# Seven products in place of eight for the queries of heads 4 to 31 of a transformer layer on eight cores

**Profiler page.** The page is one execution under the profiler, slowest core; times in us unless marked ns, Lnnn a source line. Parts: engine busy times, 40 slices in busy tenths (PEclk is TensorE's granted clock), DMA queues, the critical chain, the costliest instruction groups (busy, mean ns, idle before and its releaser), DMA issues.

```text
span 1880.8 us, 31480 instructions; the slowest of 8 cores (1877.9 to 1880.8 us)
## 1 busy us (share of the span) xinstructions
PE 1836.1 (98%) x11208; PEld 929.4 (49%) x11208; DVE 622.7 (33%) x1406; ACT 690.2 (37%) x1027; POOL 137.3 (7%) x269
## 2 busy tenths in 40 slices
PE   6999999999999999999999999999999999999996
PEld 2444455555555555555544444444555444444453
DVE  0497633333333333333310011111863022221067
ACT  2453566666666666666610011111671000000034
POOL 2110100000000000000010000000011001010000
PEclk9999999999999999999999999999999999999998
DMA  9996183333333343333395544453797555555426
GB/s 149 167 149 99 19 128 57 58 59 57 60 64 60 62 65 59 58 57 57 45 159 79 79 75 75 76 79 78 204 178 110 82 82 75 84 75 77 62 113 246
DMA packets 82501, 169.98 MB, mean 90 GB/s; under 512 B 41136, under 2 KB 43824, under 8 KB 82352
## 3 DMA queue, kind: packets, MB, share of 16 engines
q0 software_dynamic: 37008, 125.91, 43.5%
q1 hardware_dynamic: 9504, 33.66, 5.4%
q10 hardware_dynamic: 35840, 8.40, 2.5%
HBM read 268.66 MB, written 16.78 MB: 152 GB/s over the span
## 4 chain that ended last, share of the span: by engine, by line
PE 93%; DMA 3%; ACTq 1%; issue 1%; ACT 1%; DVE 0%; DVEq 0%; POOLq 0%
PE ps L532 46%; PE ps L395 23%; PE ps L480 7%; PE ps L457 6%; PE ps L349 5%; DMA RING<-wkv 2%; DMA XO<-xt 1%; ACTq L758 1%; PE ps L594 1%; PE ps L551 1%; PE ps L432 1%; PE ps L610 1%; PE ps L424 1%; PE ps L622 1%; PE ps L407 1%
## 5 line engine op out<-in xcount | busy, mean ns | idle before, releaser
L395 PE MATMUL ps<-XO,RING 128*128 128x512 bf16 x2048 | 540.4, 379 | 0.0
L785 ACT ACTIVATE PRB<-ps,ST 128x512 bf16<-128x512 f32 (+2 forms) x640 | 408.2, 643 | 249.0 <-PE ps L457 234.7
L532 PE MATMUL ps<-RING,X3T 128*128 128x512 bf16 x2048 | 457.0, 379 | 0.0
L532 PE MATMUL ps<-RING,AT 128*128 128x512 bf16 x1992 | 433.9, 379 | 0.3 <-issue 0.3
L532 PEld LDWEIGHTS ps<-RING,X3T 128*128 128x128 bf16 x2048 | 198.9, 98 | 233.4
L532 PEld LDWEIGHTS ps<-RING,AT 128*128 128x128 bf16 x1992 | 193.9, 98 | 229.9 <-issue 0.5
L395 PEld LDWEIGHTS ps<-XO,RING 128*128 128x128 bf16 x2048 | 193.2, 98 | 155.9 <-issue 7.6
L480 PEld LDWEIGHTS ps<-KV,PRB 128*128 128x128 bf16 x2304 | 183.2, 98 | 150.2 <-issue 1.7
L480 PE MATMUL ps<-KV,PRB 128*128 128x129 bf16 x2304 | 236.2, 221 | 0.8 <-DVE ON L1058 0.5
L457 PE MATMUL ps<-QT,KV 128*128 128x512 bf16 (+3 forms) x768 | 229.2, 326 | 4.9 <-ACT PRB L785 4.1
L812 ACT ACTIVATE AU<-ps 128x512 bf16<-128x512 f32 x64 | 38.2, 597 | 352.9 <-PE ps L532 352.9
(11 more groups left out here) (144 smaller groups left out, 1088.4 us busy)
## 6 DMA issues: line engine op xcount, KB each, us to landing
RING<-wq POOLq DMA_DIRECT2D x64, 512.0 KB, 6.2
RING<-wo POOLq DMA_DIRECT2D x64, 512.0 KB, 5.9
RING<-wb POOLq DMA_DIRECT2D x64, 512.0 KB, 6.0
out<-OUT SPq DMA_DIRECT2D x17, 512.0 KB, 3.7
XT<-xt POOLq DMA_DIRECT2D x16, 512.0 KB, 24.9
STG<-xq SPq DMA_DIRECT2D x16, 512.0 KB, 6.3
XQR<-xq SPq DMA_DIRECT2D x16, 512.0 KB, 5.4
XO<-xt POOLq DMA_DIRECT2D x15, 512.0 KB, 25.8
```

The costliest lines, as they stand in the source:

```text
L395: ins = e.matmul(out=self.bk(banks[half]), lhsT=self.RING[:, col:col + 128], rhs=self.XO[:, 16384 * half + 512 * ic:16384 * half + 512 * ( ...
L532: ins = e.matmul(out=self.bk(b), lhsT=A[:, a:a + 128], rhs=self.RING[:, off + 512 * c:off + 512 * (c + 1)], start=(start and c == 0), stop ...
L785: e.activation(out=self.PRB[:, pb:pb + tot], in_=self.bk(J % 2, 0, tot), func=AF.Exp, bias=self.st(24 + h % 3), scale=ISQ).then_inc(self.s ...
```

**Timings so far.**

- time, median of 3 (lowest to highest): 1882.82 us (1882.69 to 1882.88)
- the profiled execution: its own time, span of its slowest core: 1882.37 us, 1880.8 us
- spans of the eight cores: 1877.9 to 1880.8 us
- TensorE matmul busy: 1836.1 us (98%), 11208 matmuls
- ScalarE, VectorE, GpSimd busy: 690.2 us (37%), 622.7 us (33%), 137.3 us (7%)
- DMA, mean: 90 GB/s
- granted TensorE clock, by core: 0.995 to 0.997

**Reference program.**

```python
# attn(h): grouped heads, low-rank keys and values, causal softmax
q = (h @ Wq.T)                                   # 4096 -> 4096
k_cmp, v_cmp = split([h @ Wk_down.T, h @ Wv_down.T per head])   # 4096 -> 256 each
k, v = k_cmp @ Wk_up.T, v_cmp @ Wv_up.T          # 256 -> 1024 each, each used by 4 heads
attn = softmax(causal(q @ k.T / sqrt(128))) @ v
return attn @ Wo.T
# ffn(h): h @ W_base.T + b_base, and 2 of 8 experts of rank 16 by a softmax router
x = x + layernorm(attn(layernorm(x)))
x = x + layernorm(ffn(layernorm(x)))
```

**Patch.** For heads 4 to 31, two heads (4 + 2p and 5 + 2p), two halves of the 4,096 inputs and two halves of the own tokens made 8 products of 16 matmuls. Now seven products of 16 matmuls are formed from sums and differences of the weight blocks (five per pair, on VectorE, bf16) and of the token blocks (five, once, on VectorE). ScalarE copies three products out of PSUM, and VectorE combines all seven into the queries in eight operations. The factor `RSTD` is put into the tokens beforehand, on GpSimd for one half and VectorE for the other. The queries of head 2 are formed ahead of the loop; those of head 3 in heads 0 and 1. The token sums lie where keys and values of other groups lay: those of four groups go to DRAM and come back, and the turned output of heads 0 to 23 goes to DRAM and is loaded again towards the end. In the last two heads 84 matmuls of the projection are issued in place of 56. The core of the diff:

```diff
-KEYS = [w < 2 or (w - 1 < 28 and (w - 1) % 4 in (1, 2)) for w in range(32)]
+KEYS = [w <= 2 or (w % 2 == 1 and w <= 27) for w in range(32)]
...
+SLOTS = (2, 3, 0, 7, 4, 5, 6, 1, 8, 9, 10, 11)
+ROWS = (4, 5, 2, 3, 0, 1, 6, 7)
+T1W, T2W = 6, 7
+NP = 14
...
+def raw_slot(p, k):
+    return (4 * p + k) % 6
...
+def wave_units(h):
+    return (2, 8, 10) if h == 1 or h % 2 == 0 else (11, 14, 16)
...
+        self.kvs_h = nc.dram_tensor("kvs", [4, 128, KVS], BF16).ap()
+        self.ats_h = nc.dram_tensor("ats", [24, 128, 1024], BF16).ap()
...
+    def kv_place(self, g):
+        return (self.KVD, 0) if g in (3, 7) else (self.KV, KV0 + KVS * {0: 7, 1: 6, 2: 5, 4: 6, 5: 5, 6: 7}[g])
...
+    def x_part(self, i, c, n):
+        odd, half = divmod(i, 2)
+        return AP(self.XO, 16384 * half + 512 * (2 * c + odd), [[32768, 128], [1024, n], [1, 512]])
+    def x_sum(self, i, c, n):
+        return AP(self.XS, 8192 * i + 512 * c, [[24576, 128], [512, n], [1, 512]])
+    def w_half(self, slot, f):
+        return self.RING[:, 2048 * slot + 1024 * f:2048 * slot + 1024 * (f + 1)]
...
+    def at_place(self, h, b0, nb):
+        if h < 24:
+            return AP(self.ATS, 1024 * (h % 2) + 128 * b0, [[2048, 128], [128, nb], [1, 128]])
+        return AP(self.AT, 1024 * h + 128 * b0, [[32768, 128], [128, nb], [1, 128]])
...
+    def scale_x(self, e, half, k):
+        x = AP(self.XO, 16384 * half + 2048 * k, [[32768, 128], [512, 4], [1, 512]])
+        e.tensor_tensor(out=x, in0=x, in1=AP(self.RSTD, 512 * half, [[1024, 128], [0, 4], [1, 512]]),
+                        op=ALU.mult).then_inc(self.s_nrm[half], 1)
...
+        for m in range(4 * NP):
+            if m < 6:
+                e.wait_ge(self.s_unit, m + 1)
+            else:
+                p, k = divmod(m - 6, 4)
+                e.wait_ge(self.s_m, 7 * p + (2, 5, 3, 7)[k])
+                if k in (0, 2):
+                    e.wait_ge(self.s_w, 5 * p + (5, 0, 4)[k])
+            self.load_raw(e, m)
...
+        for i in range(4):
+            at = place_up(4 + i)
+            e.dma_start(out=self.kvs_h[i], in_=self.KV[:, at:at + KVS]).then_inc(self.l_sp[i], 16)
+        e.dma_start(out=self.KVD[:], in_=self.KV[:, place_up(3):place_up(3) + KVS]).then_inc(self.l_kv[3], 16)
+        for h in range(24):
+            if h in (3, 7, 11, 15):
+                g = {3: 6, 7: 4, 11: 5, 15: 7}[h]
+                t, off = self.kv_place(g)
+                e.wait_ge(self.l_sp[g - 4], 16)
+                e.wait_ge(self.s_pv, NU * (h + 1))
+                e.dma_start(out=t[:, off:off + KVS], in_=self.kvs_h[g - 4]).then_inc(self.l_kv[g], 16)
+            for n in range(3):
+                e.wait_ge(self.l_at[n], 16 * (h + 1))
+            e.dma_start(out=self.ats_h[h], in_=self.ATS[:, 1024 * (h % 2):1024 * (h % 2 + 1)]).then_inc(self.l_ats[h % 2], 16)
+        for i in range(2):
+            e.wait_ge(self.l_ats[i], 16 * 12)
...
+        for u in ROWS[:6]:
+            e.wait_ge(self.s_m, 7 * (NP - 1) + (7, 5, 4)[u // 2])
+            e.dma_start(out=AP(self.AT, 4096 * u, [[32768, 128], [1024, 4], [1, 1024]]),
+                        in_=AP(self.ats_h.tensor, 4 * u * 131072, [[1024, 128], [131072, 4], [1, 1024]])).then_inc(self.l_back[u], 16)
...
+    def pe_product(self, e, p, n):
+        i, c = divmod(n, 16)
+        b = 4 + (7 * p + i) % 2
+        slot = (T1W, raw_slot(p, 0), raw_slot(p, 2), T2W, raw_slot(p, 1), T1W, raw_slot(p, 3))[i]
+        if i < 3:
+            x = self.x_part((3, 1, 2)[i], c, 1)
+        elif i == 5:
+            x = self.x_part(0, c, 1)
+        else:
+            x = self.x_sum({3: 2, 4: 1, 6: 0}[i], c, 1)
+        if c == 0:
+            if i < 2 and p == 0:
+                e.wait_ge(self.s_qev, 7 + i)
+            elif i < 2:
+                e.wait_ge(self.s_mv, 8 * p - 1 + i)
+            elif i in (2, 3, 4):
+                e.wait_ge(self.s_ma, 3 * p + i - 1)
+            if i >= 3:
+                e.wait_ge(self.s_mv, 8 * p + (1, 2, 4, 5)[i - 3])
+            if i in (1, 2):
+                e.wait_ge(self.l_slot[slot], raw_value(p, 2 * i - 2))
+            else:
+                e.wait_ge(self.s_w, 5 * p + (1, 0, 0, 2, 3, 4, 5)[i])
+            if p == 0 and i in (1, 2):
+                e.wait_ge(self.s_xs, 12 + 4 * i)
+        col = 2048 * slot + 128 * c
+        ins = e.matmul(out=self.bk(b), lhsT=self.RING[:, col:col + 128], rhs=x, start=(c == 0), stop=(c == 15))
+        if c == 15:
+            ins.then_inc(self.s_m, 1)
...
-        for h, banks in ((0, (4, 5)), (1, (2, 3))):
-            for n in range(64):
-                self.pe_q(e, h, n, banks)
-                if h == 0 and n == 16:
-                    self.pe_spread(e, 3)
+        for half in range(2):
+            for h, banks in ((0, (4, 5)), (1, (2, 3)), (2, (0, 1))):
+                for n in range(32 * half, 32 * half + 32):
+                    self.pe_q(e, h, n, banks)
+                    if h == 0 and n == 16:
+                        self.pe_spread(e, 3)
         self.pe_up(e)
         for J in range(NJ + 2):
             h, u = divmod(J, NU)
-            if J == 0:
-                for n in range(64 // NU):
-                    self.pe_q(e, 2, n, (4, 5))
             if h < 32:
                 self.pe_scores(e, J)
-                if u == 6 and 1 <= h <= 30:
-                    e.wait_ge(self.s_max, h + 1)
-                    self.pe_norms(e, h + 1, 7)
-                if u == 8 and 1 <= h <= 30:
-                    self.pe_largest(e, h + 1, 7)
-                if h + 2 < 32:
-                    ahead = 1 if h == 0 else 0
-                    for n in range(64 * (u + ahead) // NU, 64 * min(u + ahead + 1, NU) // NU):
-                        self.pe_q(e, h + 2, n, (4, 5))
-            k = J - 30 * NU
-            if 0 <= k < 40:
-                for n in range(56 * k // 40, 56 * (k + 1) // 40):
-                    self.pe_early(e, n)
+                if 1 <= h <= 30:
+                    first, norms, largest = wave_units(h)
+                    if u == norms:
+                        if h >= 2:
+                            e.wait_ge(self.s_max, h + 1)
+                        self.pe_norms(e, h + 1, 7)
+                    if u == largest:
+                        self.pe_largest(e, h + 1, 7)
+                if h < 2:
+                    for n in range(64 * J // 40, 64 * (J + 1) // 40):
+                        self.pe_q(e, 3, n, (4, 5))
+                elif h < 30:
+                    k = 20 * (h % 2) + u
+                    for n in range(112 * k // 40, 112 * (k + 1) // 40):
+                        self.pe_product(e, (h - 2) // 2, n)
+                elif J >= 30 * NU + 2:
+                    k = J - 30 * NU - 2
+                    for n in range(56 * k // 38, 56 * (k + 1) // 38):
+                        self.pe_early(e, n // 8, n // 4 % 2, n % 4)
+                    if h == 31:
+                        for n in range(28 * u // 20, 28 * (u + 1) // 20):
+                            self.pe_early(e, n // 4, 7, n % 4)
             if J >= 2:
                 self.pe_values(e, J - 2)
...
+    def act_wave(self, e, h, i):
+        w = h + 1
+        if i == 0:
+            e.wait_ge(self.s_norm, w)
+        if i < 2:
+            self.wait_q(e, w, i)
+            src = self.q_src(w, i)
+        else:
+            g = h // 4 + 1
+            if h > 2:
+                if g >= 3:
+                    e.wait_ge(self.l_kv[g], 16)
+                e.wait_ge(self.s_mv, 8 * ((h - 4) // 2) + 6)
+            src = self.k_src(g, 2 * (h % 4 == 2) + i - 2)
+        e.activation(out=self.sq_place(w, i), in_=src, func=AF.Square).then_inc(self.s_sqr, 1)
...
+    def act_product(self, e, p, i):
+        e.wait_ge(self.s_m, 7 * p + i + 1)
+        if p > 0:
+            e.wait_ge(self.s_mv, 8 * (p - 1) + (5, 8, 6)[i])
+        if i == 2:
+            e.wait_ge(self.s_norm, 2 * p + 4)
+        e.activation(out=(self.T[0], self.T[1], self.E)[i][:], in_=self.bk(4 + (7 * p + i) % 2), func=AF.Copy).then_inc(self.s_ma, 1)
...
-                w = h + 1
-                if u in (1, 2):
-                    if u == 1:
-                        e.wait_ge(self.s_norm, w)
-                    e.wait_ge(self.s_qev, 2 * w + u)
-                    e.activation(out=self.sq_place(u - 1), in_=self.q_src(w, u - 1), func=AF.Square).then_inc(self.s_sqr, 1)
-                if u in (3, 4) and KEYS[w]:
-                    e.activation(out=self.sq_place(u - 1), in_=self.k_src(h // 4 + 1, 2 * (h % 4 - 1) + u - 3),
-                                 func=AF.Square).then_inc(self.s_sqr, 1)
+                i = u - wave_units(h)[0]
+                if 0 <= i < (4 if KEYS[h + 1] else 2):
+                    self.act_wave(e, h, i)
+            if 2 <= h < 30:
+                for i in range(3):
+                    if 20 * (h % 2) + u == (16 * i + 15) * 40 // 112:
+                        self.act_product(e, (h - 2) // 2, i)
...
+        for k in range(8):
+            self.scale_x(e, 1, k)
...
```

(203 more changed lines are left out.)

171 lines of the change are left out of this document (102 added, 69 removed).

**Predicted.** TensorE was taken to set the pace in attention: 1882.8 - 48.4 saved + 22 (ScalarE's lag) + 4 (odd heads) + 3 (heads 0 and 1) - 4 (old stalls) - 3 (last heads) = 1856 us; predicted 1855, between 1838 and 1872.

**Effect.** Slower: a run takes 1.7% more time than it did.

| | before | after |
|---|---|---|
| time | 1882.82 us (1881.62 to 1882.88) | 1914.41 and 1916.59 us |
| ratio, 95% interval | | 1.0171, 1.0153 to 1.0188 |
| span of the profiled execution | 1880.8 us | 1912.9 us |

What follows compares the result with a forecast made beforehand.

Steps and rivals of the forecast that it cites:

- The saving: Attention loop: 14 pairs of heads lose 224 matmuls at 0.216 us each, 48.4 us, all on the path.
- VectorE and DMA have room: Added weight and token sums, stores and reloads fit, VectorE being busy 33% of the span; no time was charged.
- ScalarE's lag: Even heads, units 2 to 5: 6.6 us of ScalarE work in 4.0 us; about 1.7 us stall in 13 pairs, 22 us.
- the odd heads: Odd heads of the loop: squares beside transposes on ScalarE add about 4 us.
- Heads 0 and 1: These lighter heads come closer to ScalarE's pace and add about 3 us.
- The last two heads: Heads 30 and 31 take 28 more projection matmuls into idle time, a gain of about 3 us.
- The way to slower that was named: VectorE's queue holds masks behind products waiting for ScalarE, stall 4 us a pair or more; 1890 us; slower given 0.07.
- 6 us for the start: Part of the slower case: the reordered start ahead of the loop loses 6 us more.

**Why the prediction was wrong.**

The forecast was 1855 us, faster with a chance of 0.88; measured were 1914 to 1917 us, slower by 1.7%.

**The saving was right.** 224 matmuls at 0.216 us, 48.4 us, were removed, and the steady matmul costs the same as before.

**The step that failed: "VectorE and DMA have room", argued from VectorE's 33% over the span, and no term at all for scaling the tokens.** The change multiplies the own tokens by their factor before the queries, one half on GpSimd. VectorE was busy 46.2 of 47 us in just that stretch (94 to 141 us) before the change. While GpSimd ran six scalings in a row (24.4 us), one 0.74 us operation of VectorE was held for 24.99 us; two more scalings stretched eight VectorE subtractions from 17.70 to 25.50 us. That delayed the latents of keys and values, ScalarE's copies of them out of PSUM and TensorE, which waited 18.3 us at once and whose granted clock was half (0.50) from 140 to 155 us. The first exponential of the attention came at 269.4 us where the moved matmuls alone give 242.6: 26.8 us lost. With those scalings left out, so with unscaled tokens in that half, it came at 241.9 us and the kernel took 1883.9 us, 1.0015 of the kernel before. With them on VectorE instead, 17.7 us of added work, it came at 256.8 us and the kernel took 1899.0 us. So GpSimd's block cost nearly all of the 1.7% by which the change was slower; the same work on VectorE, at the one place tried, cost about half as much, and was not free either. The Trainium skill says under "SBUF: two separate sides" of "SBUF — State Buffer" that a VectorE operation with two SBUF inputs and a GpSimd operation that reads SBUF exclude each other for a whole instruction; the trace agrees (the held operation and the subtractions have two such inputs), and here VectorE got no turn between six GpSimd instructions either. The Trainium skill also puts two-input elementwise work on GpSimd at about twice VectorE's time ("GPSIMD Engine Reference", "Engine selection"); here it was 24.36 / 6 = 4.1 against 17.69 / 8 = 2.2 us.

**ScalarE's lag was the right mechanism, at about half its size, and the odd heads were mis-sized.** The forecast was that ScalarE falls behind in the even heads, where squares for the softmax bound, transposes and product copies share units, and that TensorE then stalls: 22 us there, and 4 in the odd heads. The 14 pairs (heads 2 to 29) gained 8.5 us in place of 48.4: 39.9 us lost. The even heads 4 to 28 lost 14.2 us, of which 11.7 us were waits for exponentials; moving the even heads' bound work (squares, column sums, maximum) out of the units with transposes and product copies brought these waits to 3.6 us and gave 6.0 us in the pairs. Head 2 lost another 4.5 us. The odd heads lost 21.3 us, five times their 4. Their bound work was put where VectorE comes to the maximum only behind two sums of a product and a mask, 1.6 us together; TensorE waited 0.90 us for it in each of 14 heads, 12.7 us. Moving that work two or three units earlier, nothing else, gave 13.5 us in the pairs (ratio 1.009). With both moves, and the scaling on VectorE, the pairs took 603.2 us, still 22 us over the 580.8 that the removed matmuls alone would give; 8.2 us of that are waits for squares that the odd heads' move brought, 4.5 us waits for exponentials, and the rest was not taken apart.

**Small terms.** Heads 0 and 1 lost 8.0 us where 3 were expected; why was not tried. The last two heads lost 4.6 us where the projection's 28 extra matmuls were to fill idle time for a gain of 3: one transpose took 24.9 us to land beside reloads of 6 MB. With an eighth of the reload these heads took 36.8 us in place of 42.4, and 37.8 is what the extra matmuls alone give.

**The way to slower that was named**, VectorE's in-order queue and 6 us for the start, had the right engine. In the odd heads that queue did hold work behind products, but it was the maximum and not the masks, and the products waited for TensorE. The start lost four times the 6 us, by GpSimd.

The cause, then: GpSimd's scaling cost 27 us ahead of the loop, and the loop gave back 40 of the 48 us saved, some 30 of them seen as waits for VectorE and ScalarE. The 1.7% is the block; that no gain was left without it is the loop. With the scaling on VectorE and both moves the kernel took 1882.7 and 1884.1 us, level with before (1884.1). What leaving GpSimd out, both moves and a lighter reload give together was not run.

**What to carry to other kernels.**

A busy share over the span says nothing of the stage where added work lands: look up each added operation's own stretch, and price every one, also those that only prepare operands. Work put on GpSimd beside a critical VectorE can cost VectorE all of its duration, as with these two-input operations on SBUF; here moving it to the fuller engine was the faster choice. A loop whose units get shorter needs its small work between engines placed anew, by what stands ahead of it in each engine's queue: moving one reduction by two or three units was worth 13.5 us.

**What was not expected of the hardware.**

Six GpSimd operations on SBUF, 24.36 us back to back, held one VectorE operation of 0.74 us for 24.99 us, though three more of its kind behind it then took 0.74 us each. During TensorE's stop of 18.3 us behind it the granted clock fell to half (1.2 GHz), and it was still 0.50 from 150 to 155 us, when matmuls ran again; the stage from 141 to 190 us shows a mean granted clock of 0.78, where it had been 1.00. A transpose by DMA, 7.9 us in the median of its stretch, took 24.9 us beside 1 MB loads that took 25.0 us.
